# Expert rows weighted and added straight into the output by the scatter, with one row buffer for each output group

**Profile.** How to read it: one execution, slowest core, us unless ns; L and a number is a source line. 1 busy time by engine, 2 the same in 40 slices (tenths; PEclk the granted TensorE clock), 3 DMA queues, 4 the chain that set the end, 5 groups by cost and what they waited for, 6 DMA issues and landing times.

```text
span 1396.6 us, 15931 instructions
## 1 busy us (share of the span) xinstructions
PE 1159.1 (83%) x4817; PEld 687.1 (49%) x4817; DVE 915.3 (66%) x2031; ACT 475.9 (34%) x911; POOL 489.9 (35%) x449
## 2 busy tenths in 40 slices
PE   3899999946767759999998999999888827788793
PEld 1444444523456445555556555555655425456561
DVE  5788888888797777777776777777556653212213
ACT  3554444445434662222223222222322212232232
POOL 4777788964363323000000000000016561423442
PEclk9999999977989889999999999999999968889997
DMA  4311111100000140000370000000001124332305
GB/s 140 113 59 59 58 59 58 59 0 1 1 1 1 38 173 16 16 23 23 141 308 8 15 15 23 23 15 0 16 29 52 40 75 127 86 102 68 88 27 190
DMA packets 60255, 81.86 MB, mean 59 GB/s; under 512 B 8684, under 2 KB 34686, under 8 KB 59681
## 3 DMA queue, kind: packets, MB, share of 16 engines
q1 hardware_dynamic: 55265, 72.54, 16.5%
q0 software_dynamic: 4672, 8.55, 1.9%
q10 hardware_dynamic: 256, 0.03, 0.0%
HBM read 33.77 MB, written 31.99 MB: 47 GB/s over the span
## 4 chain that ended last, share of the span: by engine, by line
PE 48%; issue 4%; another core or an unknown queue 3%; DVE 3%; ACT 2%; DMA 1%; SPq 0%; POOL 0%; POOLq 0%; ACTq 0%; DVEq 0%
PE banks L1700 45%; PE banks L1735 2%; DMA arena<-expert_out_scratch 1%; PE banks L1755 1%; PE banks L1903 0%; DVE arena L2466 0%; DMA arena<-expert_in_scratch 0%; ACT arena L1398 0%; DVE arena L2407 0%; ACT arena L1459 0%; DVE arena L2272 0%; SPq L932 0%; ACT arena L1443 0%; DVE arena L2276 0%
## 5 line engine op out<-in xcount | busy, mean ns | idle before, releaser
L1700 PE MATMUL banks<-arena 128*128 128x128 f32 (+4 forms) x1480 | 399.0, 406 | 33.2 <-issue 19.5
L1700 PEld LDWEIGHTS banks<-arena 128*128 128x128 f32 (+1 forms) x1480 | 207.4, 194 | 118.8 <-issue 86.2
L1572 PE MATMUL banks<-arena,ident 128*128 128x512 f32 x368 | 175.1, 608 | 10.5 <-DVE arena L2037 9.4
L1151 POOL DMA_INDIRECT expert_out_scratch<-arena x80 | 81.0, 1012 | 137.6 <-DVE arena L2484 115.8
L1029 POOL TENSOR_TENSOR arena<-arena 128x512 f32<-128x512 f32 x96 | 112.2, 1194 | 17.1 <-ACT arena L1192 17.1
L1572 PEld LDWEIGHTS banks<-arena,ident 128*128 128x128 f32 x368 | 67.7, 194 | 88.1 <-issue 64.9
L1385 ACT ACTIVATE arena<-banks 128x512 f32<-128x512 f32 x64 | 38.2, 597 | 175.5 <-PE banks L1735 175.5
L2037 DVE TENSOR_TENSOR arena<-arena,banks 128x512 f32<-128x512 f32 x152 | 96.2, 675 | 0.5 <-PE banks L1572 0.5
L1118 POOL IOTA arena<- 128x32 f32 x1 | 0.2, 214 | 262.7 <-DVE ttt_val_w L2283 262.7
L1459 ACT ACTIVATE arena<-banks,b_s 128x410 f32<-128x410 f32 (+1 forms) x84 | 49.5, 602 | 99.0 <-PE banks L1700 78.8
L1700 PEld LDWEIGHTS banks<-ttt_proj_w,arena 128*128 128x128 f32 x512 | 67.5, 193 | 31.7 <-issue 29.2
(11 more groups left out here) (361 smaller groups left out, 2118.4 us busy)
## 6 DMA issues: line engine op xcount, KB each, us to landing
arena<-arena SPq DMA_DIRECT2D x64, 224.0 KB
arena<-expert_in_scratch SPq DMA_DIRECT2D x14, 580.5 KB
expert_in_scratch<-arena SPq DMA_DIRECT2D x4, 1225.5 KB
expert_in_scratch<-arena SPq DMA_DIRECT2D x5, 967.5 KB
arena<-kT_scratch SPq DMA_DIRECT2D x16, 256.0 KB, 2.6
arena<-k_scratch SPq DMA_DIRECT2D x16, 256.0 KB, 2.6
arena<-in_L_ffn_W_dram SPq DMA_DIRECT2D x16, 256.0 KB
arena<-expert_out_scratch SPq DMA_DIRECT2D x8, 512.0 KB, 8.0
```

The costliest lines, as they stand in the source:

```text
L1151: pool.indirect_dma_start(out=y_dram, out_offset=bass.IndirectOffsetOnAxis(ap=y_at[0:r, s, j:j + 1], axis=0), in_=yo[0:r, b, j % 4, :], in ...
L1572: m = nc.tensor.matmul(bank[ACC[b % 2]][:], ident[:], src, start=first, stop=last)
L1700: return nc.tensor.matmul(out_, lhsT, rhs, start=start, stop=stop)
```

**Starting point.**

- time, median of 3 runs: 1397.79 us (1392.41 to 1400.61)
- the profiled execution: 1398.35 us, span 1396.6 us
- TensorE (PE) busy: 1159.1 us, 83% of the span
- VectorE (DVE) busy: 915.3 us, 66%
- ScalarE (ACT) busy: 475.9 us, 34%
- GpSimd (POOL) busy: 489.9 us, 35%

**Task.**

```python
xt = layernorm(x).reshape(T, D)                # T = 4096, D = 128
probs = softmax(xt @ Wg + bg)
gate_vals, exp_idx = top_k(probs, 2)
gate_vals = gate_vals / sum(gate_vals, axis=-1)
capacity = ceil(1.2 * T * 2 / 8)               # 1229 rows for one expert
# every token's row goes to its place in each chosen expert's buf, if there is room (keep)
h  = gelu(einsum('ecd,edf->ecf', buf, W1) + b1)
ye = einsum('ecf,efd->ecd', h, W2) + b2
gathered = ye[eidx, pos] * (gates * keep)
x = x + sum(gathered.reshape(2, T, D), axis=0)
```

**Patch.** The scatter of the experts' rows goes straight to the output with an add. The buffer for the rows, its filling with zeros, its loads, and the weighting and the sum behind them are gone. The output is first stored with x. The gates are made inside the routing for each batch of 512 tokens and travel as two more elements of each row. ScalarE multiplies each row tile by its gate before the scatter. Each of the three output groups has a row buffer of its own, and GpSimd waits for all scatters of an expert before it issues the next one's. The diff is cut to its core; in it `powers` holds base, exponent and result of the powers that GpSimd takes.

```diff
-        yo = view(o10, 2, TPB, D)
-        o10 += 2 * TPB * D
+        yo = view(o10, 3, TPB, D)
+        o10 += 3 * TPB * D
...
-        yo_put = [signal(f"yo_put{s}", 16) for s in range(2)]
+        yo_put = [signal(f"yo_put{s}", 16) for s in range(3)]
+        YO_BASE, ISSUED = (1, 1, 0), (TPB, TPB, CT - 2 * TPB)
...
+            o_v = out.rearrange("b (p c) d -> p b (c d)", c=TPB)
+
+            def store_x(q):
+                sp.wait_ge(x3_ready.sem, x3_ready.at((q + 1) * NB // NQ))
+                sl = slice(q * NB // NQ, (q + 1) * NB // NQ)
+                sp.dma_start(o_v[:, sl, :], XB[:, sl, :]).then_inc(stored.sem, stored.unit)
+            for q in range(NQ - 1):
+                store_x(q)
...
             load_w(0, 0)
             load_w(1, 1)
+            store_x(NQ - 1)
             sp.wait_ge(scattered.sem, scattered.at(NA))
...
-            for s in range(2):
-                sp.wait_ge(yo_put[s].sem, yo_put[s].at(YO_FIRST + CT * NE // 2))
-            y_v = y_dram.rearrange("(k b p c) d -> k p b (c d)", p=P, k=TOPK, c=TPB)
-            for q in range(NQ):
-                sl = slice(q * NB // NQ, (q + 1) * NB // NQ)
-                for k in range(TOPK):
-                    sp.dma_start(Y[:, k].rearrange("p (b c) d -> p b (c d)", c=TPB)[:, sl, :], y_v[k][:, sl, :]).then_inc(y_in[q].sem, y_in[q].unit)
-
-            o_v = out.rearrange("b (p c) d -> p b (c d)", c=TPB)
-            for q in range(NQ):
-                sp.wait_ge(out_lot.sem, out_lot.at(q + 1))
-                sl = slice(q * NB // NQ, (q + 1) * NB // NQ)
-                sp.dma_start(o_v[:, sl, :], XB[:, sl, :]).then_inc(stored.sem, stored.unit)
+            for q in range(3):
+                sp.wait_ge(yo_put[q].sem, yo_put[q].at(YO_BASE[q] + ISSUED[q] * NE))
             sp.wait_ge(stored.sem, stored.at(NQ))
...
             for g in range(1, NB + 2):
+                lo, hi = (0 if g <= NB else TPB), (2 * TPB if g >= 2 else TPB)
                 if g <= NB:
                     pool.wait_ge(rt["ve"].sem, rt["ve"].at(g))
-                    pool.tensor_tensor(out=gs[:, 4, :], in0=gs[:, 3, :], in1=minus_half[:], op=ALU.pow).then_inc(rt["inv"].sem, rt["inv"].unit)
+                if g >= 2:
+                    pool.wait_ge(rt["apart"].sem, rt["apart"].at(g - 1))
+                if g >= 3:
+                    pool.wait_ge(rt["gated"].sem, rt["gated"].at(3 * (g - 2)))
+                pool.tensor_tensor(out=powers[:, 2, lo:hi], in0=powers[:, 0, lo:hi], in1=powers[:, 1, lo:hi], op=ALU.pow).then_inc(rt["inv"].sem, rt["inv"].unit)
                 if g >= 3:
                     for a in range((g - 2) * GA - LATE, (g - 2) * GA):
                         scatter(a)
...
+                    pool.wait_ge(rt["gated"].sem, rt["gated"].at(3 * (g - 1)))
                     pool.wait_ge(rt["xn"].sem, rt["xn"].at(g - 1))
...
+            pool.wait_ge(stored.sem, stored.at(NQ))
             with pool.Fori(0, NE // 2) as i:
                 for s in range(2):
                     for q in range(3):
-                        pool.wait_ge(ex["y"].sem, ex["y"].at(6 * i + 3 * s + q + 1))
+                        pool.wait_ge(yo_put[q].sem, yo_put[q].at(YO_BASE[q] + ISSUED[q] * (2 * i + s)))
                         pool.sem_inc(waited.sem, 1)
-                        b = (q + s) % 2
+                    for q in range(3):
+                        pool.wait_ge(y_scaled.sem, y_scaled.at(6 * i + 3 * s + q + 1))
+                        pool.sem_inc(waited.sem, 1)
                         for j in range(4 * q, min(4 * q + 4, CT)):
                             r = P if j < CT - 1 else CL
                             pool.indirect_dma_start(
-                                out=y_dram, out_offset=bass.IndirectOffsetOnAxis(ap=y_at[0:r, s, j:j + 1], axis=0),
-                                in_=yo[0:r, b, j % 4, :], in_offset=None, bounds_check=TOPK * T - 1, oob_is_err=False).then_inc(yo_put[b].sem, yo_put[b].unit)
+                                out=out_rows_dram, out_offset=bass.IndirectOffsetOnAxis(ap=y_at[0:r, s, j:j + 1], axis=0),
+                                in_=yo[0:r, q, j % 4, :], in_offset=None, bounds_check=T - 1, oob_is_err=False, compute_op=ALU.add).then_inc(yo_put[q].sem, yo_put[q].unit)
...
-            act.wait_ge(rt["shifted"].sem, rt["shifted"].at(1))
-            nc.scalar.activation(PR, LG, ACT.Exp).then_inc(rt["exp"].sem, rt["exp"].unit)
+
+            def scaled_rows(e, s, q):
+                act.wait_ge(ex["y"].sem, ex["y"].at(3 * e + q + 1))
+                for j in range(4 * q, min(4 * q + 4, CT)):
+                    r = P if j < CT - 1 else CL
+                    ins = nc.scalar.activation(yo[0:r, q, j % 4, :], yo[0:r, q, j % 4, :], ACT.Copy, scale=y_gate[0:r, s, j:j + 1])
+                ins.then_inc(y_scaled.sem, y_scaled.unit)
...
+                for q in range(3):
+                    scaled_rows(e, s, q)
             by_pairs(act, NE - 2, expert)
...
-            for q in range(NQ):
-                act.wait_ge(y_in[q].sem, y_in[q].at(TOPK))
-                for k in range(TOPK):
-                    for n in range((2 * q + 1) * TPB, (2 * q + 2) * TPB):
-                        ins = nc.scalar.activation(Y[:, k, n, :], Y[:, k, n, :], ACT.Copy, scale=gate_k[:, k, n:n + 1])
-                ins.then_inc(y_scaled.sem, y_scaled.unit)
+                if z == FCH + FCH // 2:
+                    scaled_rows(NE - 1, 1, 0)
+            for q in (1, 2):
+                scaled_rows(NE - 1, 1, q)
...
-            for q in range(NQ):
-                pe.wait_ge(y_scaled.sem, y_scaled.at(q + 1))
-                if q >= 2:
-                    pe.wait_ge(out_lot.sem, out_lot.at(q - 1))
-                for k in range(TOPK):
-                    t = mm(bank[q % 2][:], ident[:], Y[:, k, (2 * q + 1) * TPB:(2 * q + 2) * TPB, :].rearrange("p c d -> p (c d)"), start=k == 0, stop=k == TOPK - 1)
-                t.then_inc(y_summed.sem, y_summed.unit)
...
+                TT(powers[:, 1, TPB:], gs[:, 9, :], best, ALU.subtract).then_inc(rt["apart"].sem, rt["apart"].unit)
...
+            def gates_of(g):
+
+                tiles, gt = slice(g * TPB, (g + 1) * TPB), rt["gated"]
+                ratio, first, apart = powers[:, 2, TPB:], XR[:, tiles, D + 1], XR[:, tiles, D + 2]
+                dve.wait_ge(rt["inv"].sem, rt["inv"].at(g + 2))
+                v.tensor_scalar(gg, ratio, 1.0, None, ALU.add).then_inc(gt.sem, gt.unit)
+                dve.wait_ge(gt.sem, gt.at(3 * g + 1))
+                v.reciprocal(first, gg).then_inc(gt.sem, gt.unit)
+                dve.wait_ge(gt.sem, gt.at(3 * g + 2))
+                v.scalar_tensor_tensor(apart, ratio, -1.0, first, ALU.add, ALU.mult).then_inc(gt.sem, gt.unit)
...
-                v.tensor_copy(y_at[:, s, 0:CT - 1], y_id[:, s, 0:CT - 1])
-                v.tensor_copy(y_at[0:CL, s, CT - 1:CT], y_id[0:CL, s, CT - 1:CT]).then_inc(at_ready.sem, at_ready.unit)
+                full, rest = slice(0, CT - 1), slice(CT - 1, CT)
+                TT(y_part[:, s, full], bn_l[:, s, full, D + 2], second_at[:, bass.ds(e * CT, CT - 1)], ALU.mult)
+                TT(y_part[0:CL, s, rest], bn_l[0:CL, s, rest, D + 2], second_at[0:CL, bass.ds(e * CT + CT - 1, 1)], ALU.mult).then_inc(at_summed.sem, at_summed.unit)
+                v.tensor_copy(y_at[:, s, full], bn_l[:, s, full, D])
+                v.tensor_copy(y_at[0:CL, s, rest], bn_l[0:CL, s, rest, D])
+                dve.wait_ge(at_summed.sem, at_summed.at(e + 1))
+                TT(y_gate[:, s, full], y_part[:, s, full], bn_l[:, s, full, D + 1], ALU.add)
+                TT(y_gate[0:CL, s, rest], y_part[0:CL, s, rest], bn_l[0:CL, s, rest, D + 1], ALU.add).then_inc(at_ready.sem, at_ready.unit)
                 dve.wait_ge(at_ready.sem, at_ready.at(e + 1))
...
-                    earlier = sum(min(4 * y % 12 + 4, CT) - 4 * y % 12 for y in range(3 * s + q) if (y % 3 + y // 3) % 2 == b)
-                    dve.wait_ge(yo_put[b].sem, yo_put[b].at(YO_FIRST + CT * i + earlier))
+                    dve.wait_ge(yo_put[q].sem, yo_put[q].at(YO_BASE[q] + ISSUED[q] * e))
                     if q < 2:
-                        TT(yo[:, b], bank[5 + b][:].rearrange("p (c d) -> p c d", d=D),
+                        TT(yo[:, q], bank[5 + b][:].rearrange("p (c d) -> p c d", d=D),
                                       b2_b[:, bass.ds(e, 1), :].to_broadcast([P, TPB, D]), ALU.add).then_inc(ex["y"].sem, ex["y"].unit)
                     else:
-                        TT(yo[:, b, 0:1, :], bank[5 + b][:, 0:D].unsqueeze(1), b2_b[:, bass.ds(e, 1), :], ALU.add)
-                        TT(yo[0:CL, b, 1:2, :], bank[5 + b][0:CL, D:2 * D].unsqueeze(1), b2_b[0:CL, bass.ds(e, 1), :], ALU.add).then_inc(ex["y"].sem, ex["y"].unit)
+                        TT(yo[:, q, 0:1, :], bank[5 + b][:, 0:D].unsqueeze(1), b2_b[:, bass.ds(e, 1), :], ALU.add)
```

(81 more changed lines are left out.)

**Outcome.** Faster: a run takes 2.9% less time than it did.

The kernel after takes 1359.12 us (median of 10 runs, 1355.04 to 1361.5), against 1398.47 us for the kernel before on the same chips. The ratio is 0.9714, with a 95% interval of 0.9695 to 0.9733: 39 us faster, where 14 us had been forecast. The profiled execution took 1356.5 us, with a span of 1354.4 us.

A forecast was written before the change was run, and what follows sets the result against it. The prediction took TensorE to set the pace in the experts and the end to be a plain chain; 1397.8 - 23.6 + 4 + 3.5 + 2 gave about 1384 us, range 1373 to 1402 us.

The forecast's parts named there:

- The loss in the experts: In the eight experts: ScalarE's scaling delays each next expert's first activation, 0.5 us for each of seven, 3.5 us added.
- GpSimd's 115.8 us of waits: In the experts: GpSimd, which issues the row scatters, sits idle 115.8 us for rows while TensorE sets the pace.
- The scaling on ScalarE: In the experts: ScalarE scales the last two tiles (0.6 us) before the next expert's first activation; 0.5 us allowed each.
- The end: After the last scatter lands: loads, weighting, sum and stores go, -23.6 us; scaling and later last scatters add 4 us.
- the way to a slower kernel: In the experts: adding scatters over 2.7 us each make experts wait; at 4 us, about 1480 us; chance of slower 0.16.
- The gates inside the routing: In the routing, before the last scatters: one longer power and three small VectorE steps add 2 us.

**Why the prediction was wrong.**

**The main cause.** In the kernel before, GpSimd issued plain indirect scatters 1.28 us apart, and while it did so TensorE's signals to ScalarE (the semaphore counts that tell of a finished product) came late, up to 3.5 us apart where 0.69 us was due. ScalarE's Gelus, which stand between the products with W1 and those with W2, waited for them. TensorE then idled, 3.8 of 8.5 us in one expert, and its granted clock fell to half for 3.4 to 10.2 us of each of six experts. Together that cost about 7.9 us in each of the six, which took 27.0 us there and 19.1 us with adding scatters; the first, beside whose Gelus no scatter is issued, took 19.6 us in both. Of these 47.5 us the half clock can account for about 19 at most, an estimate: it was granted for 37.5 us of the six experts, in which work takes twice as long. The adding scatters of the change are 1.86 us apart, and under them the signals are on time. Shown by one edit at a time on the kernel before: the add alone, nothing else changed, took it from 1398.3 to 1362.5 us; a small memset behind each plain scatter, which set them 1.65 us apart, took it, with a third row buffer, to 1351.3 us; the third buffer without a pause left it at 1396.0 us (ratio 0.9986).

**The loss in the experts, forecast as +3.5 us, was a gain of 35.8 us.** This is the step that failed. The prediction took TensorE for what sets the pace there and read from GpSimd's 115.8 us of waits that its scatters don't matter; it put what they do to TensorE at nothing, and could only add ScalarE's scaling to an expert of 27 us. TensorE was on the chain, but it was itself held up, and the change of scatter took that away. Nor does TensorE set the pace after it: the chain then runs through GpSimd, whose first scatters of two experts lie 21.5 us apart. The signs were in the trace before: a Gelu every 1.2 to 3.5 us in an engine that needs 0.60 us for one, "remote" as what ended some of the waits, TensorE's granted clock at 0.50 in the middle of each expert, and an average of 0.89 over the experts. An expert's twelve Gelus took 13.5 to 17 us there and 8.7 us in the first expert. That comparison inside one trace would have shown what is lost.

**The scaling on ScalarE** was rightly called cheap by its own length: it starts the next expert's Gelus about 0.7 us after VectorE leaves the last group. With it and GpSimd's wait for all scatters of an expert, the seven experts take 146.0 us, and with the same adding scatters but without the two 134.4 us: 1.7 us for each, where the prediction had 0.5 us. No run separates the two; the chain points to the wait, since GpSimd's scatters come round every 21.5 us with it and every 19.1 us without.

**The end, forecast as -23.6 + 4 us.** The chain behind the last scatter did go, from 24.9 to 5.3 us. But the last scatter itself moved back: it ends 39.7 us after the last expert's first Gelu, where it ended 24.5 us after it before. For an expert GpSimd needs nine steps of 1.86 us, a landing of 3.1 to 3.9 us and about 1 us until it issues again, 21.5 us in the mean, more than the 19.2 us of an expert that nothing holds up; it is behind when the last expert begins, whose first scatter starts only after two of its three groups were ready. So 15.2 of 19.6 us were given back. The prediction had seen this mechanism, and named it as the way to a slower kernel (over 2.7 us for a scatter); at 1.86 us it bites all the same, because the experts no longer take 27 us.

**The gates inside the routing, forecast as +2 us,** cost 0.2 us: from the last GpSimd step ahead of the routing to the first Gelu there were 159.9 us before and 160.1 us after.

**Where the intended gain went.** Adding into the output was to save the passage through the second buffer. The kernel with the old end kept, adding scatters and three buffers took 1357.8 us, and the full change 1359.1 us. What the shorter end saves, 12.4 us (45.0 against 57.4 us from the last expert's first Gelu on), the longer experts give back, 11.6 us. The gain of the change is no larger than the one that a slower scatter brings by itself, and the old scatter with a pause brings at least as much.

**The third buffer** pays most once ScalarE scales rows. Without it the kernel after took 1400.4 us: VectorE waited 56 us in all for scatters to land before it left the third group, ScalarE 50 us behind it, and the next expert's Gelus behind both. In the kernel before it was worth nothing that the runs resolve with plain scatters (1396.0 us), and about 5 us with adding ones.

**What stays open.** Why scatters issued close together hold up TensorE's signals. It seems to be the signals, more than the products, that wait: three of them come within 0.13 us at the end of the hold-up, where one product takes 0.69 us. SyncE is caught too: beside the six experts of the kernel before, 17 of its 78 steps on registers and branches that wait for no semaphore took about 0.7 us; with adding scatters and three buffers none of 77 did, with the memset behind each scatter 3 took 0.55 to 0.69 us. TensorE's late signals lie near multiples of 0.7 us apart (1.4, 2.1, 3.5 and 2.8 us), as if both waited their turn for something shared, which is a guess. The Trainium skill (DMA: Bandwidth & Descriptors, section SWDGE vs HWDGE vs iDMA) says that for a DMA issued from GpSimd, software on its cores computes the descriptors and writes them to rings in SBUF, and that an accumulating DMA can be issued in no other way. The trace agrees that the issue itself is work (0.97 us plain, 1.55 us adding, for the same 128 rows); whether those writes are what stands in TensorE's way no run here shows. Nor was it tested whether the pause works by the distance between scatters or by what GpSimd does in it: a memset and a wait for its own semaphore.

**What to carry to other kernels.**

When an engine that should be the bottleneck shows gaps put down to "issue" or "remote", or half clock in the midst of work, compare the same loop body in an iteration in which the other engines are quiet: the difference is the price of the neighbour. A stream of indirect DMAs from GpSimd is such a neighbour, and if it has slack, try to spread its issues out; 0.4 us more between them, with a memset in the gap, was worth 3% here. And test the parts of a change singly, since the part that pays need not be the one that it was made for. The Trainium skill (DMA: Bandwidth & Descriptors, section Rules for kernel authors) says that an accumulating DMA must wait for the semaphore of an earlier one on the same bytes. In this kernel an expert's last scatter lands 3.1 to 3.9 us after its issue begins, and GpSimd stands idle for it 2.6 to 3.4 us ahead of each next expert; that has to stand in the sum.

**What the runs showed of the hardware.**

- Plain indirect scatters of 128 rows of 512 bytes, issued from GpSimd 1.28 us apart, delayed TensorE's signals, to 3.5 us between two where 0.69 us was due; the same scatters 1.65 us apart, with a memset between them, did not.
- An adding scatter to HBM costs GpSimd 1.55 us in place of 0.97 us, goes out in packets of 512 bytes where the plain one's are mostly of 4096, and the last of an expert's lands 3.1 to 3.9 us after its issue begins, where the last plain one of its kernel landed after 2.2 us.
- TensorE's granted clock, 1.00 in the 8.5 us in which it was held up, was 0.50 in the 6.8 us that followed, and 0.99 again in the 1.8 us behind them, in which it was busy throughout.
